# Attention scores on quarters of the TensorE array, and a later beta addition on GpSimd

## The diff under test

A score unit was one pair of heads against all 1556 keys: a block-diagonal query operand of 128 rows by 112 columns, and four matmuls of 389 columns. Now a unit is four heads against half of the keys: for each of two key ranges four matmuls of 64 rows by 56 columns, one in each quarter of the array; the second half of the keys has four more of 56 columns for the latents. The two halves of a head have maxima of their own, so VectorE and ScalarE work out weights that merge them (`below`, `away`, `weight`), ScalarE builds the diagonal of weights in four instructions, the two halves of the sum land in two halves of `acc`, VectorE multiplies both by the weights and GpSimd adds them (`merge_c`). The exponential of a unit becomes two instructions, one for each pair of banks, and so does the copy of a turn. Turns and normalising rows go from 18 to 16 a batch; the normalising row has 448 columns instead of 224. GpSimd no longer copies queries, latent keys and latents (`copies_c`, `latents_c` go), and its beta addition comes behind the addition of key 3. A score unit needs the keys of two pairs, so units 0 and 1 wait for additions 0 and 1, units 2 and 3 for additions 2 and 3. In the cut below the removed functions, which stand above in the kernel, are left out.

```diff
--- before.py
+++ after.py
 EARLY = ["X0", "X1", "S1", "T00", "X2", "P0", "T01", "P1", "P2", "P3", "E1", "T02", "K00", "P4", "P5",
-         "S2", "T03", "K01", "T10", "P6", "P7", "T11", "K02", "P8", "T12", "K10", "E2", "P9", "T13", "K11",
-         "P10", "P11", "K12", "P12", "R"]
-LATE = ["S3", "T20", "K20", "K21", "T21", "P0", "P1", "P2", "E3", "T22", "P3", "K22", "P4", "H0", "T23",
+         "S2", "K01", "T10", "P6", "P7", "T11", "K02", "P8", "T12", "K10", "E2", "P9", "T13", "K11",
+         "W", "P10", "P11", "K12", "P12", "R"]
+LATE = ["S3", "T20", "K20", "K21", "T21", "P0", "P1", "P2", "E3", "T22", "P3", "K22", "P4", "H0",
         "P5", "S0", "P6", "T30", "H1", "K30", "T31", "H2", "P7", "P8", "T32", "K31", "E0", "H3", "P9",
-        "T33", "H4", "H5", "P10", "P11", "P12", "K32", "R"]
+        "T33", "H4", "W", "H5", "P10", "P11", "P12", "K32", "R"]
+HK = S // 2
+HALF_W = [HK // 2, (HK + Q) // 2]
+ROWS = 64 + Q
 ARENA = 41300
 RING = 15
-TURNS = 18
-HALF = H1 * Q // 2
+TURNS = 16
+QUAD = 4 * Q
 class Batch:
...
+            def max_c(b, u):
+                g, half = u // 2, u % 2
+                dve.wait_ge(s_done, NP1 * b.n + u + 1)
+                dve.tensor_reduce(smax[0:ROWS, g, half, :],
+                                  score4[0:ROWS, :, 0:HALF_W[half]].rearrange("p (r k) w -> p r k w", r=2),
+                                  AX.XY, ALU.max, negate=True).then_inc(smax_done, 1)
+                if half:
+                    n = 2 * (2 * b.n + g)
+                    dve.wait_ge(smax_done, NP1 * b.n + u + 1)
+                    dve.tensor_tensor(least[0:ROWS], smax[0:ROWS, g, 0, :], smax[0:ROWS, g, 1, :], ALU.min)\
+                       .then_inc(below_step, 1)
+                    dve.wait_ge(below_step, n + 1)
+                    dve.tensor_tensor(below[0:ROWS, g], least[0:ROWS].unsqueeze(1).broadcast_to([ROWS, 2, 2]),
+                                      smax[0:ROWS, g], ALU.subtract).then_inc(below_step, 1)
+            def weigh_c(b, g):
+                n = 4 * (2 * b.n + g)
+                dve.wait_ge(exp1_done, NP1 * b.n + 2 * g + 2)
+                dve.wait_ge(away_done, 2 * b.n + g + 1)
+                dve.tensor_tensor(parts[0:ROWS], away[0:ROWS, g], rsum1[0:ROWS, b.s, g], ALU.mult)\
+                   .then_inc(weight_step, 1)
+                dve.wait_ge(weight_step, n + 1)
+                dve.tensor_tensor(whole[0:ROWS], parts[0:ROWS, 0, :], parts[0:ROWS, 1, :], ALU.add)\
+                   .then_inc(weight_step, 1)
+                dve.wait_ge(weight_step, n + 2)
+                dve.reciprocal(whole[0:ROWS], whole[0:ROWS]).then_inc(weight_step, 1)
+                dve.wait_ge(weight_step, n + 3)
+                dve.tensor_tensor(weight[0:ROWS, g], away[0:ROWS, g],
+                                  whole[0:ROWS].unsqueeze(1).broadcast_to([ROWS, 2, 2]), ALU.mult)\
+                   .then_inc(weight_step, 1)
             def finish_c(b, h, r):
                 dve.wait_ge(t_free, r + 1)
                 dve.wait_ge(pvc_done, 2 * b.n + h + 1)
+                if not b.first:
+                    dve.wait_ge(merged, 2 * b.n + h - 1)
+                dve.tensor_tensor(prod[h], acc[:, 0:2 * QUAD], rb[h], ALU.mult).then_inc(pxa_done, 1)
...
+            def merge_c(b, h):
+                pool.wait_ge(pxa_done, 2 * b.n + h + 3)
+                if h == 0:
+                    pool.wait_ge(s_done, NP1 * (b.n + 1))
+                to = pxa[:, 4 * h:4 * h + 4].rearrange("p (c r) b q -> p r c b q", r=2)[:, :, :, b.n, :]
+                one, two = (prod[h][:, k * QUAD:(k + 1) * QUAD].rearrange("p (r c q) -> p r c q", r=2, c=2)
+                            for k in range(2))
+                pool.tensor_tensor(to, one, two, ALU.add).then_inc(merged, 1)
...
-            def early_c(b, last=False):
+            def early_c(b):
                 add_c(b, 2)
+                add_c(b, 3)
                 beta_c(b)
-                add_c(b, 3)
-                if not last:
-                    copies_c(b.next())
+                if not b.first:
+                    merge_c(Batch(b.i - 1 + b.s, 1 - b.s), 0)
             def late_c(b):
                 n = b.next()
                 add_c(n, 0)
                 add_c(n, 1)
-                latents_c(n)
+                if not b.first:
+                    merge_c(Batch(b.i - 1 + b.s, 1 - b.s), 1)
                 gamma_c(n)
...
+            def scores_c(b, u):
+                g, half = u // 2, u % 2
+                w = HALF_W[half]
+                pe.wait_ge(add_done, NP1 * b.n + 2 * g + 2)
+                pe.wait_ge(exp1_done, NP1 * b.n + u)
+                for k in range(2):
+                    start = half * HK + k * w
+                    keys = min(w, S - start)
+                    for c in range(2):
+                        for r in range(2):
+                            rows, a = slice(64 * r, 64 * r + 64), 2 * g + c
+                            mm = pe.matmul(score4[64 * c:64 * c + Q, 2 * r + k, 0:keys],
+                                           q1[rows, a, b.n * Q:(b.n + 1) * Q], kr[b.s][rows, a, start:start + keys],
+                                           start=True, stop=True)
+                    if keys < w:
+                        for c in range(2):
+                            for r in range(2):
+                                rows, a = slice(64 * r, 64 * r + 64), 2 * g + c
+                                mm = pe.matmul(score4[64 * c:64 * c + Q, 2 * r + k, keys:w],
+                                               q1[rows, a, b.n * Q:(b.n + 1) * Q],
+                                               kl[rows, a, b.n * Q:(b.n + 1) * Q], start=True, stop=True)
                 mm.then_inc(s_done, 1)
+            def turn(b, u, q, use):
                 if q == 0:
+                    pe.wait_ge(exp1_done, NP1 * b.n + u + 1)
+                if not (b.first and u + q == 0):
                     pe.wait_ge(t_free, use)
+                for k in range(4 if q < 3 else 2):
+                    r, at = k % 2, (2 * q + k // 2) * KP
+                    n = KP if q < 3 else Q
+                    mm = pe.transpose(misc[0:n, k * ROWS:(k + 1) * ROWS], prob[u % 2][0:ROWS, r, at:at + n],
+                                      ident[0:ROWS, 0:ROWS])
                 mm.then_inc(t_full, 1)
             def sum_c(b, h, c, turned):
+                half = c >= NC // 2
                 if c == 0:
                     pe.wait_ge(t_free, turned)
                     pe.wait_ge(pxa_done, 2 * b.n + h + 2)
                     if h == 0:
                         pe.wait_ge(l2_done, b.n + 1)
+                if c == NC and h == 0 and b.first:
+                    pe.wait_ge(lat_in, 2 * SEG)
+                mm = pe.matmul(acc[:, half * QUAD:(half + 1) * QUAD],
+                               xn[b.s][0:KP, c, :] if c < NC else lat_nat[0:Q, b.n, :],
+                               prob_t[0:KP, h, c, :] if c < NC else prob_l[0:Q, h, :],
+                               start=(c == 0), stop=(c in (NC // 2 - 1, NC)), skip_group_check=True)
                 if c == NC:
                     mm.then_inc(pvc_done, 1)
             def scale_c(b, h, use):
+                pe.wait_ge(wdiag_done, 2 * b.n + h + 1)
                 pe.wait_ge(t_free, use)
+                pe.matmul(misc[:, 0:2 * QUAD], ones[0:ROWS, :],
+                          wdiag[0:ROWS].rearrange("p a b -> p (a b)"),
                           start=True, stop=True).then_inc(t_full, 1)
...
+            def exp_c(b, u):
+                g, half = u // 2, u % 2
+                w = HALF_W[half]
+                act.wait_ge(smax_done, NP1 * b.n + u + 1)
+                for r in range(2):
+                    ins = act.activation(prob[u % 2][0:ROWS, r, 0:2 * w].rearrange("p (k w) -> p k w", k=2),
+                                         score4[0:ROWS, 2 * r:2 * r + 2, 0:w],
+                                         ACT.Exp, bias=smax[0:ROWS, g, half, r:r + 1],
+                                         accum_out=rsum1[0:ROWS, b.s, g, half, r:r + 1])
+                ins.then_inc(exp1_done, 1)
+                if half:
+                    act.wait_ge(below_step, 2 * (2 * b.n + g + 1))
+                    act.activation(away[0:ROWS, g].rearrange("p a b -> p (a b)"),
+                                   below[0:ROWS, g].rearrange("p a b -> p (a b)"), ACT.Exp).then_inc(away_done, 1)
+            def turn(b, u, q, use):
+                g, half = u // 2, u % 2
                 act.wait_ge(t_full, use + 1)
+                n, k = (KP, 4) if q < 3 else (Q, 2)
+                to = prob_t[0:KP, g, 6 * half + 2 * q:6 * half + 2 * q + 2, :].rearrange("p c k -> p (c k)") \
+                    if q < 3 else prob_l[0:Q, g, :]
+                rows = misc[0:n, 0:k * ROWS].rearrange("p (k x) -> p k x", k=k)
+                for c in range(2):
+                    ins = act.activation(to.rearrange("p (k c q) -> p k c q", k=k, c=2)[:, :, c, :],
```

(105 more changed lines are left out.)

## What the kernel has to compute

```python
xn = layer_norm(x, gamma_x, beta_x); ln = layer_norm(latents, gamma_l, beta_l)
q = split(ln @ Wq) * scale                         # 8 batches, 8 heads, 56 x 64
k = concat([rope(split(xn @ Wk)), split(ln @ Wk)]) # 1500 + 56 keys
v = concat([split(xn @ Wv), split(ln @ Wv)])
attn = softmax(q @ k.T)
out = merge(attn @ v) @ Wo
```

## Where the time went without the edit

| | |
|---|---|
| median of 3 runs | 701.94 us (694.75 to 703.42) |
| the profiled execution | 700.57 us, span 698.8 us |
| TensorE matmuls busy | 586.5 us (84%) |
| VectorE busy | 515.3 us (74%) |
| GpSimd busy | 356.4 us (51%) |
| ScalarE busy | 328.8 us (47%) |
| chain that ended last | PE 43%, DVE 23%, issue 8%, DMA 8%, ACT 7%, POOL 6% |

### One profiled run, no edit

How to read it: one execution, slowest core, us unless ns; L and a number is a source line. 1 busy time by engine, 2 the same in 40 slices (tenths; PEclk the granted TensorE clock), 3 DMA queues, 4 the chain that set the end, 5 groups by cost and what they waited for, 6 DMA issues and landing times.

```text
span 698.8 us, 10031 instructions
## 1 busy us (share of the span) xinstructions
PE 586.5 (84%) x3787; PEld 376.0 (54%) x3787; DVE 515.3 (74%) x943; ACT 328.8 (47%) x570; POOL 356.4 (51%) x200
## 2 busy tenths in 40 slices
PE   1566999998999998863886899997999999999881
PEld 1323564645555454432344576675667667676661
DVE  6795788796978887976865787968568787975225
ACT  1312565545555555650244455646375564743400
POOL 7205666655666665633471726549173754747000
PEclk9957999999999999978879899999999999999995
DMA  5723222023202150021415126171342517133000
GB/s 142 175 65 107 104 57 53 17 67 126 73 6 64 29 127 1 2 88 44 102 44 133 44 67 155 44 178 44 93 113 57 137 45 177 44 93 85 0 1 13
DMA packets 20715, 52.70 MB, mean 75 GB/s; under 512 B 6444, under 2 KB 10348, under 8 KB 20668
## 3 DMA queue, kind: packets, MB, share of 16 engines
q1 hardware_dynamic: 18964, 42.85, 25.5%
q10 hardware_dynamic: 1704, 9.22, 4.3%
HBM read 16.42 MB, written 0.23 MB: 24 GB/s over the span
## 4 chain that ended last, share of the span: by engine, by line
PE 43%; DVE 23%; issue 8%; DMA 8%; ACT 7%; POOL 6%; SPq 5%; POOLq 0%; DVEq 0%; ACTq 0%
PE banks L1192 8%; DMA arena<-arena 6%; PE banks L995 6%; PE banks L1033 5%; POOL arena L879 4%; PE banks L1218 4%; PE banks L1137 4%; DVE arena L433 3%; PE banks L1017 3%; PE banks L982 3%; PE banks L979 3%; PE banks L1204 3%; SPq L763 2%; ACT ctx_nat L1321 2%; DVE arena L564 2%
## 5 line engine op out<-in xcount | busy, mean ns | idle before, releaser
L879 POOL TENSOR_TENSOR arena<-arena 128x1500 f32<-128x1500 f32 x32 | 109.2, 3415 | 149.1 <-DMA arena<-arena 149.1
L433 DVE TENSOR_REDUCE arena<-banks 112x1 f32<-112x500 f32 x192 | 124.4, 673 | 39.7 <-PE banks L995 38.8
L834 POOL TENSOR_TENSOR arena<-arena 125x896 f32<-125x896 f32 x48 | 100.0, 2084 | 41.5 <-ACT arena L1332 40.6
L1192 PE MATMUL banks<-arena 128*112 128x389 f32 x256 | 95.6, 517 | 5.2 <-ACT arena L1388 5.2
L1218 PE MATMUL banks<-arena 125*128 125x224 f32 x416 | 99.1, 357 | 1.0 <-DVE arena L586 1.0
L1395 ACT ACTIVATE arena<-banks 125x448 f32<-125x448 f32 x96 | 52.2, 544 | 91.7 <-PE banks L1204 91.5
L569 DVE TENSOR_REDUCE arena<-banks 112x1 f32<-112x1556 f32 x32 | 56.8, 1776 | 49.5 <-PE banks L1192 49.5
L1332 ACT ACTIVATE arena<-banks 125x896 f32<-125x896 f32 x96 | 87.7, 914 | 9.8 <-PE banks L1017 9.2
L564 DVE TENSOR_TENSOR arena<-banks,arena 128x500 f32<-128x500 f32 x96 | 64.4, 671 | 25.6 <-POOL arena L879 13.5
L1218 PEld LDWEIGHTS banks<-arena 125*128 125x128 f32 x416 | 74.2, 192 | 9.6 <-issue 1.3
L995 PE MATMUL banks<-arena 96*112 96x500 f16 x192 | 74.1, 420 | 5.9 <-DVE arena L479 3.6
(11 more groups left out here) (165 smaller groups left out, 865.2 us busy)
## 6 DMA issues: line engine op xcount, KB each, us to landing
arena<-arena SPq DMA_DIRECT2D x128, 187.5 KB, 3.4
arena<-arena SPq DMA_DIRECT2D x96, 93.8 KB, 2.2
ctx_nat<-in_ctx ACTq DMA_DIRECT2D x6, 672.0 KB
ctx_nat<-in_ctx ACTq DMA_DIRECT2D x4, 750.0 KB
ctx_nat<-in_ctx SPq DMA_DIRECT2D x2, 750.0 KB
arena<-in_ctx ACTq DMA_DIRECT2D x2, 750.0 KB
arena<-arena SPq DMA_DIRECT2D x12, 112.0 KB, 2.3
ctx_nat<-in_ctx SPq DMA_DIRECT2D x2, 672.0 KB
```

The costliest lines, as they stand in the source:

```text
L433: dve.tensor_reduce(max3[0:112, k // 3, k % 3:k % 3 + 1], bank[0:112, 0:NB], AX.X, ALU.max)\
L834: pool.tensor_tensor(psum[0:KP], pt[0][0:KP] if k == 1 else psum[0:KP], pt[c % RING_P][0:KP], ALU.add).then_inc(pooled, 1)
L879: pool.tensor_tensor(kr[b.s][:, a, 0:S], kr[b.s][:, a, 0:S], us[a % 2], ALU.add)\
L1192: mm = pe.matmul(score4[0:112, k, 0:SB], qp[b.s][:, p, :], kr[b.s][:, p, k * SB:(k + 1) * SB], start=True, stop=True)
```

## Forecast, written ahead of the run

TensorE was taken as the limit in stage c, busy 36.74 of 38.40 us a batch. Its floor falls about 3.8 us, 2 to 3 are lost, so 1 us a batch, 8 us in all, is gained: 693 us, between 676 and 716.

## Timing with the edit

The kernel now needs 7.7% more time.

The changed kernel takes 753.34 us (751.10 to 758.36) against 701.45 us of the kernel before in the same comparison: a ratio of 1.077, 95% interval 1.068 to 1.086, so 7.7% slower. The profiled execution spans 750.4 us. Some executions of a kernel run over 1.5% longer than its fastest: the ratios, and the times given for the two runs with the old wait (704.79 and 692.91 us as medians of all executions), leave them out, though the profile of the first of the two (708.70 us) is one of them.

A forecast was written before the change was run, and what follows sets the result against it.

The forecast's parts named there:

- the sum: Stage c, eight steady batches: TensorE's savings less added work and delays, leaving 1 us gained a batch, 8 us in all.
- TensorE's own saving: Scores in stage c: array quarters overlap, about 1.1 us less a unit, 4.5 us a batch; normalising row returns some 0.7.
- the two sorts of unit: Score units in stage c: first half of the keys 1.5 us; 1.8 us with the four small latent matmuls.
- TensorE's floor: TensorE's busy time in stage c, 36.74 of 38.40 us a batch: to fall by about 3.8 us, 30 in all.
- What was given back: Stage c: ScalarE's added instructions, 6 to 8 us a batch busy, and VectorE's delayed chains; 2 to 3 us lost.
- the chains caught behind GpSimd: VectorE's some twelve tiny dependent operations a batch wait for GpSimd additions; a caught chain loses up to 3.6 us.
- The slower case: Stage c: every maximum's and weight chain caught, ScalarE waits, turns late; 40.5 us a batch, 718 us; slower: chance 0.21.

## Review

### Why the prediction was wrong

The forecast was 693 us, between 676 and 716; the kernel took 753.34 us.

- **The main cause, which the sum left out.** A score unit of four heads needs the rotated keys of two pairs. So the first score unit of each batch waits for GpSimd's second key addition, where it used to wait for the first. That addition ends 12 to 14 us after the previous batch's last score unit starts, in the kernel before as in the changed one, because the last piece of the key must first be multiplied, pass through the DMA (in one batch 9.7 us until its addition started) and be added. Before, the first unit started some 4 us ahead of the end of this addition and its maximum began ahead of it too; now all of it comes after. In five batches TensorE stood still for 4.0 to 5.4 us, and the unit then ran 2.77 us instead of 1.49 us at the lower clock. From the end of the addition to the batch's second score unit it took 14.6 to 16.6 us in these batches, where it had taken 6.9 to 8.0. With the old wait put back in the changed kernel (the second pair's keys left out of the first half, the matmuls the same in number and size) it took 701.5 us instead of 753.3. The kernel before with the new wait and beta's new place took 735.0 us, with beta's new place alone 690.5: by the ratios the wait costs 6.5%, some 45 us. The whole loss is 52 us. The description of the change named this dependency, but the prediction added up the busy time of each engine and never asked when the second key is there: the wait stood at nothing in its sum.
- **TensorE's own saving was right for the scores, too large for the engine.** The forecast took 1.5 us and 1.8 us for the two sorts of unit instead of 2.79 us. At full clock they span 1.49 us and about 1.6 us (594.13 to 595.72). That the quarters overlap, row halves too, is shown by this: at the 0.35 us that one pass of 389 columns took in the kernel before (2.79 us for eight), 16 passes one after another would be over 5 us. The Trainium skill, "TensorEngine Tiling (Array Packing)", section "Tiling Modes", says that tiles work independently of each other; the trace agrees, with 16 passes in 1.49 us. But TensorE's floor was to fall by 3.8 us a batch, 30 us in all. With the old wait back, its busy time is 572.9 us instead of 586.5 us, and in two batches at full clock (with the two-operand form taken out of the small operations on VectorE as well) 34.8 us instead of 37.1 us, so 2.3 us a batch. The scores' own busy time there fell by 4.6 us and the normalising row's rose by 0.9 us, close to the forecast; where the rest went was not found.
- **What was given back was partly as forecast.** Of the chains caught behind GpSimd the prediction said that they would cost 2 to 3 us a batch, together with the added work. With the old wait in place, taking the two-operand form out of the five small operations brought 701.5 to 691.5 us, 1.2 us a batch. ScalarE's busy time rose by 35 us, 4.4 us a batch, not 6 to 8.
- **The slower case had the wrong mechanism.** It named maxima and weights caught behind additions, at 718 us. With the old wait in place that is worth 10 us; the dependency is worth 45 to 50.
- **Beta's new place helps, but not here.** Alone in the kernel before it gives 690.5 us, 1.1% less. In the changed kernel it gives nothing (754.1 us with beta in its old place). That the wait for the second addition hides the gain there fits this, but is not shown by itself.
- **What stays open.** With the old wait and without the two-operand form in the small operations the changed kernel is 1.0% faster than before, which is what beta's place alone gives. So over the whole kernel the shorter scores brought nothing that could be measured. In two batches at full clock they did: 37.1 and 37.3 us from second unit to second unit, against 38.3 to 38.8 us in the kernel before with beta's new place alone. The next two batches of that run took 38.7 and 40.7 us, at a granted clock of 0.96. The longer exponentials, copies and weight diagonals of ScalarE, behind which TensorE waited 12.5 us in 8 times at the normalising row of that run, may have used the gain up; that was not isolated. Neither run with the old wait is a usable kernel, since keys are left out. No order was tried in which a unit's first pair is scored before the second pair's keys are there.

### What to carry to other kernels

When a unit of work is regrouped, list for each new unit the inputs that it needs and the time at which the last of them lands, before adding up busy times: here a larger group made a unit wait for one addition more, which cost 45 to 50 us while the change took 14 us off TensorE's busy time. Look for a stretch in the old trace whose length the change does not touch (12.7 us from the last score unit to the second addition) and ask which work lies within it; work that the change pushes out of it comes on top. Moving the waiting slot later in the list helps little where another engine waits for the same event: with the first unit moved behind other work the kernel still took 744.3 us, and TensorE's stall came back at the normalising row.

### What the runs showed of the hardware

- A small operation of VectorE with both inputs in SBUF took 0.16 us where nothing held it up. One such operation on 120x2 elements took 1.13 us in the mean of 16, and one on 120x4 up to 3.36 us behind a beta addition of GpSimd; a reciprocal on 120x2, in the place of the first, took 0.17 us, beside a running addition of GpSimd too. The Trainium skill, "SBUF — State Buffer", section "Who interferes with whom", says that a VectorE instruction with two SBUF inputs contends with a GpSimd instruction that reads SBUF, and one with a single SBUF input outside the two-port modes does not. The traces agree. The price is what is left of GpSimd's operation, whatever the size of the one held up: 112x224 elements took 3.31 us beside a GpSimd operation of 3.44 us in the kernel before, 120x4 took 3.35 us beside one of 3.42 us.
- Time that an engine loses in this way is not time that the kernel loses: taking it away cut VectorE's busy time by 46 us and the kernel's time by 10.
- A stall of 4.8 us nearly doubled the price of the matmuls behind it: a granted clock of 0.52 over the next 5 us, at 1.2 GHz for nearly all of it, and 2.77 us for 1.49 us of scores.
